# Loading the first pair's x in runs of two pixels, transposing it in 64x64 tiles, and moving two later transposes ahead of the loop

## The chip, the cores and the metric

The kernel runs on one core of a Trainium2 chip. The metric is the device time of one execution in microseconds (us). Five engines work side by side: TensorE (PE), VectorE (DVE), ScalarE (ACT), GpSimd (POOL) and SyncE (SP), which here only issues DMA transfers. They wait for each other through semaphores that the kernel names.

## The reference

Input x has 4 images of 64 x 64 pixels with 64 channels, in float32. Two blocks are added to it in turn:

```python
x = x + _L0_conv_ref(_gn(x), W_qkv, b_qkv, rel_pos, W_out, b_out)   # 8x8 windows, shifted by 4, 2 heads
x = x + _L1_conv_ref(_gn(x), Wf, bf, Wg, bg, Wh, bh)                # attention along each row, sigmoid gates
```

`_gn` normalises each image over groups of two channels: mean and variance run over all 4096 pixels of the image. So nothing of the first attention can start on an image before the whole image has been read and its statistics are made. The first block computes q, k and v per window, adds a relative position bias and a mask to the scores, takes the softmax, weighs v and projects. The second one does f, g, h projections, a 64 x 64 sigmoid gate per row, and weighs h.

## The kernel before

Images are handled in two pairs; the channels of the two images of a pair fill the 128 partitions. Each pair has 8 chunks of 8 image rows (512 columns), so there are 16 chunks, numbered 0 to 15; `image` holds all of them, transposed to channels by pixels.

**Start.** SP loads the chunks into eight `x_in` buffers (L284), pixels on partitions, in runs of 64 floats (256 bytes). ACT issues the second image's transfers of the first `SHARED` chunks (L735). For each of the first pair's chunks PE makes four 128x128 transposes (`transpose_x`, L440) into one of four PSUM banks (`xt_bank`), ACT moves the bank to `image` (`move_x`, L742) and DVE makes its statistics (`x_statistics`, L864). The chunk with index 0 comes last (`loaded`), as it needs rows from both ends of the image, and its statistics are read straight from the bank. Between the chunks PE runs matmuls on `ident` (`keep_warm`, L451), whose output nobody reads. DVE's first statistics stand behind a wait for `made`, two masks that POOL builds (L320 to L329).

**Group norm of the first pair.** DVE aggregates (L878), PE averages channel pairs (L447), DVE forms the variance (L887 to L891), waits for `b_qkv_landed` (the small bias loads that POOL issues at L333), scales two biases (L896, L898), waits for ACT's square root (L748) and takes the reciprocal (L900). Then it normalises chunks 0 and 1 (L905), and PE starts on q and k of chunk 0 (`queries_keys`, L477).

**Ahead of the loop.** PE: q, k of chunk 0, transposes of x chunks 9, 10 and 11, scores (L498), values (L515), q, k and values of chunk 1. DVE: sets the columns of ones in `v_bd` (L968), adds the bias to chunk 0's scores (L914) and finds row maxima (L919) in two halves, normalises chunk 2, copies the values of chunk 1 (L980).

**The loop.** Step i on PE: q and k of chunk i+2, then in steps 1 to 3 the transposes of x chunk 12+i, transposed scores of the first half (L526), scores of chunk i+1, transposed scores of the second half, transposed output of chunk i-1 (L555), weighted values (L544), values of chunk i+2, projection of chunk i-1 (L565), weighted values of the second half. In step 0 the transposes of chunk 12 stand behind the second transposed scores, and the first weighted values wait until ACT has moved that chunk out of `o0_bank`. POOL subtracts the row maxima (L413) and normalises chunk i+3 (L378). `X_STATISTICS` says which x chunks' statistics DVE makes in which step: 8, 9, 10, 12 in step 0; 11, 13 in step 1; 14 in step 2; 15 in step 3. At the end of step 3 the second pair's group norm is aggregated, in step 4 its variance is made, and POOL computes 1/sqrt by three Newton iterations of three operations each (`inverse_root`, L385 to L395). Steps 11 and 12 do the same for the first pair's group norm of the second block, and a last one follows for its second pair. After the loop the row attention runs over the 16 chunks.

## Time and profile before

| | us |
|---|---|
| median of 3 runs | 177.8 (177.31 to 179.44) |
| the profiled execution | 177.36 |
| its span, first to last instruction | 175.6 |
| PE busy | 156.1 (89%) |
| DVE busy | 131.3 (75%) |
| ACT busy | 128.9 (73%) |
| POOL busy | 80.4 (46%) |

The 1.8 us between span and time lie outside the instructions. Busy shares are averages over the whole span; the start, the loop and the row attention have different limits, and the change touches only the start and the first steps of the loop, and a computation on POOL. Times in rows are microseconds from the span's start.

### The profile page before, as it was taken

How to read it: one execution, taken by the hardware profiler on the slowest of the kernel's cores; microseconds unless marked ns; L12 is line 12 of the kernel's file. 1: busy time of each engine (PE TensorE's matmuls, PEld its weight loads, DVE VectorE, ACT ScalarE, POOL GpSimd, SP SyncE). 2: the span in 40 equal slices, each digit the busy share in tenths (PEclk: the TensorE clock that was granted, in tenths of full speed). 3: DMA queues.
4: the chain of work that ended last, by engine and by line, in shares of the span. 5: the costliest groups of instructions: out<-in, count | busy, mean ns of one | idle time of the engine just before them, and what ended most of it. 6: DMA issues, size and time to landing. Idle time of an engine off the chain costs nothing.

```text
span 175.6 us, 8307 instructions
## 1 busy us (share of the span) xinstructions
PE 156.1 (89%) x3632; PEld 119.3 (68%) x3632; DVE 131.3 (75%) x310; ACT 128.9 (73%) x226; POOL 80.4 (46%) x157
## 2 busy tenths in 40 slices
PE   4768858999998899999999998897879999999980
PEld 4747746778767677777777785675557877878760
DVE  0447698899899898889888996985777666676541
ACT  2454886789787679787978776766956999999940
POOL 8999553653665964575457468534001400000000
PEclk9999999999999999999999999999999999999996
DMA  6997940000000000000000000000002533534443
GB/s 140 215 173 173 228 90 9 17 6 0 4 4 4 0 4 4 4 0 4 6 4 4 0 4 4 0 4 0 4 4 64 121 97 93 123 77 117 117 97 92
DMA packets 35765, 9.25 MB, mean 53 GB/s; under 512 B 35697, under 2 KB 35697, under 8 KB 35729
## 3 DMA queue, kind: packets, MB, share of 16 engines
q1 hardware_dynamic: 33296, 8.08, 21.6%
q10 hardware_dynamic: 2112, 0.52, 1.6%
q8 instruction: 29, 0.48, 1.2%
q0 software_dynamic: 320, 0.12, 0.4%
q14 instruction: 8, 0.06, 0.1%
HBM read 4.52 MB, written 4.19 MB: 50 GB/s over the span
## 4 chain that ended last, share of the span: by engine, by line
PE 62%; DVE 17%; POOL 7%; SPq 3%; issue 3%; DMA 3%; ACT 2%; DVEq 0%; POOLq 0%
PE s_bank L498 8%; PE pt_bank L526 8%; PE qk_bank L477 6%; PE o_bank L544 6%; PE pt_bank L683 5%; PE pt_bank L670 5%; PE o_bank L627 4%; PE qk_bank L643 4%; DVE scores_s L914 4%; POOL scores_s L413 3%; SPq L284 3%; PE s_bank L657 3%; PE s_bank L515 3%; DVE row_max L919 3%; PE pt_bank L565 3%
## 5 line engine op out<-in xcount | busy, mean ns | idle before, releaser
L413 POOL TENSOR_TENSOR scores_s<-scores_s,row_max 128x512 f32<-128x512 f32 x32 | 33.0, 1050 | 37.3 <-DVE row_max L919 37.3
L914 DVE TENSOR_TENSOR scores_s<-s_bank,score_bias 128x512 f32<-128x512 f32 x32 | 20.7, 685 | 10.7 <-PE s_bank L498 10.7
L777 ACT ACTIVATE probs_t<-pt_bank 128x512 f32<-128x512 f32 x32 | 19.1, 596 | 10.5 <-PE pt_bank L526 10.5
L526 PE MATMUL pt_bank<-ident,scores_s 128*128 128x128 f32 x128 | 20.7, 285 | 4.3 <-POOL scores_s L413 4.3
L544 PEld LDWEIGHTS o_bank<-v_bd,probs_t 128*64 128x64 f32 x512 | 17.6, 137 | 9.0 <-issue 7.9
L762 ACT ACTIVATE k_bd<-qk_bank,bias_k_bd,head_mask 128x512 f32<-128x512 f32 x30 | 23.3, 782 | 0.0
L544 PE MATMUL o_bank<-v_bd,probs_t 128*64 128x66 f32 x512 | 21.9, 228 | 0.7 <-ACT image L742 0.7
L526 PEld LDWEIGHTS pt_bank<-ident,scores_s 128*128 128x128 f32 x128 | 13.5, 140 | 11.6 <-POOL scores_s L413 8.6
L919 DVE TENSOR_REDUCE row_max<-scores_s 128x8 f32<-128x512 f32 x32 | 20.4, 676 | 0.1
L1019 DVE COPY y_out<-pt_bank 128x512 f32<-128x512 f32 x16 | 11.1, 691 | 11.0 <-PE pt_bank L683 10.2
L758 ACT ACTIVATE q_t<-qk_bank,bias_qs 128x512 f32<-128x512 f32 x15 | 10.3, 687 | 11.6 <-PE qk_bank L477 11.5
L477 PE MATMUL qk_bank<-xn,w_qkv_bd 64*64 64x256 f32 x256 | 17.5, 388 | 1.3 <-DVE xn L905 1.3
L378 POOL TENSOR_SCALAR xn<-image,rstd,shift 128x32 f32<-128x32 f32 (+1 forms) x39 | 18.5, 488 | 0.0
L498 PE MATMUL s_bank<-k_bd,q_t 64*64 64x128 f32 x512 | 17.6, 275 | 0.2 <-issue 0.2
L938 DVE SCALAR_TENSOR_TENSOR image<-pt_bank,bias_o,image 128x256 f32<-128x256 f32 (+2 forms) x48 | 15.9, 386 | 2.1 <-PE pt_bank L565 2.1
L770 ACT ACTIVATE v_bd<-s_bank 64x512 f32<-64x512 f32 x28 | 16.8, 599 | 0.6 <-PE s_bank L515 0.3
L821 ACT ACTIVATE f_bd<-o_bank,bias_f_bd,batch_mask 128x256 f32<-128x256 f32 x28 | 14.3, 560 | 2.3 <-PE o_bank L627 1.5
L498 PEld LDWEIGHTS s_bank<-k_bd,q_t 64*64 64x64 f32 x512 | 13.9, 133 | 2.6 <-issue 2.4
L927 DVE TENSOR_TENSOR o_tok<-o_bank,rec_sum 128x256 f32<-128x256 f32 x32 | 13.6, 424 | 1.1
L826 ACT ACTIVATE g_bd<-o_bank,bias_fg 32x256 f32<-32x256 f32 x28 | 13.1, 466 | 0.7
L1011 DVE TENSOR_TENSOR h_tok<-qk_bank,bias_h 128x512 f32<-128x512 f32 x16 | 11.0, 689 | 2.7 <-PE qk_bank L643 2.6
L830 ACT ACTIVATE gate_t<-s_bank 128x512 f32<-128x512 f32 x16 | 9.6, 597 | 3.3 <-PE s_bank L657 3.0
(109 smaller groups left out, 291.2 us busy)
## 6 DMA issues: line engine op xcount, KB each, us to landing
out_dram<-y_out SPq DMA_DIRECT2D x28, 128.0 KB, 2.4
x_in<-in_x_dram SPq DMA_DIRECT2D x24, 128.0 KB, 3.3
x_in<-in_x_dram ACTq DMA_DIRECT2D x4, 128.0 KB, 4.3
x_in<-in_x_dram SPq DMA_DIRECT2D x8, 64.0 KB, 2.8
out_dram<-y_out SPq DMA_DIRECT2D x8, 64.0 KB, 1.9
rel_run<-in_L_conv_rel_pos_dram POOLq DMA_DIRECT2D x4, 28.2 KB, 5.5
bias_qkv<-in_L_conv_b_qkv_dram POOLq DMA_DIRECT2D x6, 0.2 KB, 2.7
w_qkv_bd<-in_L_conv_W_qkv_dram SPq DMA_DIRECT2D x2, 48.0 KB, 2.9
```

The costliest lines, as they stand in the source:

```text
L378: pool.tensor_scalar(dst, src, rstd[0][:, pair:pair + 1], shift[0][:, pair:pair + 1], ALU.mult, ALU.add).then_inc(xn_ready, 1)
L413: pool.tensor_tensor(p, p, row_max[i % 2][:, half].unsqueeze(2).to_broadcast([P, NW, Q]), ALU.subtract).then_inc(s_shifted, 1)
L477: last = pe.matmul(qk_bank[half * HALF:(half + 1) * HALF, b, t * HT:(t + 1) * HT], w_qkv_bd[rows, t, rows], xn[i % 2][rows, half * HT:(hal ...
L498: last = pe.matmul(by_window[b * Q:(b + 1) * Q, half, n // 2, n % 2], q_t[i % 2][rows, b, n], k_bd[i % 2][rows, b, n], start=True, stop=True)
L526: last = pe.transpose(pt_bank[:, half, n * P:(n + 1) * P], scores_s[i % 2][:, half, 2 * n:2 * n + 2].rearrange("p w2 k -> p (w2 k)"), iden ...
L544: last = pe.matmul(by_window[t2 * Q:(t2 + 1) * Q, :, b, h], probs_t[i % 2][:, half, t2 * HEADS + h, b * Q:(b + 1) * Q], v_bd[i % V_BUFS][: ...
L762: act.activation(k_bd[i % 2][:, :, :, h], qk_bank[:, :, HT:T].rearrange("p b (w k) -> p b w k", k=Q), ACT.Identity, bias=bias_k_bd[:, h:h ...
L770: act.activation(v_bd[i % V_BUFS][half].rearrange("p b t h w d -> p b (t h) w d")[:, :, :, w2, 0:D], values[half, :, 0:HT].rearrange("p b ...
L777: act.activation(probs_t[i % 2][:, half].rearrange("p t q -> p (t q)"), pt_bank[:, half], ACT.Exp).then_inc(exp_done, 1)
L914: dve.tensor_tensor(scores_s[i % 2][:, half].rearrange("p (t2 w) k -> p t2 (w k)", t2=2), s_bank[:, half].rearrange("p (t2 x) -> p t2 x", ...
L919: dve.tensor_reduce(row_max[i % 2][:, half], scores_s[i % 2][:, half], AX_X, ALU.max).then_inc(max_ready, 1)
L938: dve.scalar_tensor_tensor(out=into, in0=of, scalar=bias_o[:, :], in1=into, op0=ALU.add, op1=ALU.add).then_inc(x1_done, 1)
```

## The change

It does these things:

1. The first pair's x is read through `x_twos`: a partition holds two neighbouring pixels, so that a run is 128 floats (512 bytes) in place of 64. The bytes are the same, and so is the number of transfers. `SHARED` goes from 4 to 6: ACT issues six transfers and SP twelve for the first pair.
2. `transpose_twos` turns such a chunk with 16 matmuls of 64x64 against `ident`, each writing every other column of a bank. A chunk now takes two banks (two halves of 256 columns), so there are three such pairs of banks, `x_banks`, and PE waits for the chunk three before in place of four before. ACT's move and the last chunk's statistics read two banks. `keep_warm` and the first group norm's matmul write other banks.
3. x chunks 12 and 13 are transposed ahead of step 0, into `s_bank`, after a wait for `s_moved`; 14 and 15 follow in steps 1 and 2. Steps 0 and 3 have no such transposes. ACT's moves follow them. `X_STATISTICS` has 8 and 9 ahead of the loop, then 10, 11, 12 in step 0, 13, 14 in step 1, 15 in step 2.
4. The columns of ones in `v_bd` are set by POOL, after `gn_scaled`. DVE normalises chunk 2 before it finds the second half's row maxima of chunk 0.
5. A Newton iteration on POOL has two operations in place of three, and one operation ahead of the three iterations makes -0.5 times the variance.

```diff
-    SHARED = 4
+    SHARED = 6
+    LATE = 2
+    x_twos = x.rearrange("b (g r) (w e) c -> b (r w) g (e c)", r=SHIFT, e=2)
...
-        gn_bank = ((qk_bank[:, 0], o0_bank), (o0_bank, o0_bank))
+        gn_bank = ((o1_bank, o0_bank), (o0_bank, o0_bank))
+        x_banks = (pt_bank, qk_bank, s_bank)
...
-            return xt_bank[i % 4] if i < CHUNKS - LOADS else o0_bank
+            if i < CHUNKS - LOADS:
+                return xt_bank[i % 4]
+            return s_bank[:, i - CHUNKS + LOADS] if i < CHUNKS - LATE else o0_bank
...
-        X_STATISTICS = {0: (ROWS, ROWS + 1, ROWS + 2, ROWS + 4), 1: (ROWS + 3, ROWS + 5), 2: (ROWS + 6,), 3: (ROWS + 7,)}
+        X_STATISTICS = {0: (ROWS + 2, ROWS + 3, ROWS + 4), 1: (ROWS + 5, ROWS + 6), 2: (ROWS + 7,)}
...
+                of, into = (x_twos, twos(i)) if i < ROWS else (x_rows, x_in[i % SLOTS])
+                for dram, sbuf in pieces(of, into, i // ROWS, loaded(i) % ROWS, (0,) if i < SHARED else (0, 1)):
...
             pool.wait_ge(gn_scaled, 1)
+            pool.wait_ge(v_cleared, V_BUFS)
+            pool.wait_ge(bias_step, BIAS_STEPS)
+            for u in range(V_BUFS):
+                for w2 in range(2):
+                    part = v_bd[u][w2 * HALF:(w2 + 1) * HALF].rearrange("p b t h w d -> p (b t h) w d")
+                    pool.memset(part[:, :, w2, D:DS], 1.0).then_inc(ones_set, 1)
+            pool.wait_ge(ones_set, 2 * V_BUFS)
...
+                pool.tensor_scalar(root_half[:, :], root_var[:, :], -0.5, None, ALU.mult).then_inc(root_step, 1)
                 for k in range(NEWTON):
...
+                    pool.tensor_scalar(root_err[:, :], y, y, root_half[:, :], ALU.mult, ALU.mult).then_inc(root_step, 1)
+                    pool.wait_ge(root_step, at + 2 * k + 4)
+                    pool.tensor_scalar(y, root_err[:, :], 1.5, y, ALU.add, ALU.mult).then_inc(gn_rooted if k == NEWTON - 1 else root_step, 1)
...
+            def transpose_twos(i):
+                pe.wait_ge(x_landed[i], transfers(loaded(i) % ROWS))
+                for g in range(2):
+                    for e in range(2):
+                        for m in range(2):
+                            for half in range(2):
+                                b, rows = (m + half) % 2, slice(half * HALF, (half + 1) * HALF)
+                                by_column = x_banks[i % 3][b * C:(b + 1) * C, half, 0:HT].rearrange("c (g x e) -> c g e x", g=2, e=2)
+                                last = pe.matmul(by_column[:, g, e], twos(i)[rows, g, b, e * C:(e + 1) * C], ident[rows, rows],
+                                                 start=True, stop=True)
+                last.then_inc(xt_done, 1)
...
             for i in range(ROWS):
-                if i >= 4:
-                    pe.wait_ge(xt_moved, i - 3)
-                transpose_x(i)
+                if i >= 3:
+                    pe.wait_ge(xt_moved, i - 2)
+                transpose_twos(i)
                 keep_warm(1)
...
             values(1)
+            pe.wait_ge(s_moved, 2)
+            for i in range(CHUNKS - LOADS, CHUNKS - LATE):
+                transpose_x(i)
             for i in range(CHUNKS - 2):
...
-                if 0 < i < LOADS:
+                if 0 < i <= LATE:
                     pe.wait_ge(o_ready, 2 * i - 1)
-                    transpose_x(CHUNKS - LOADS + i)
+                    transpose_x(CHUNKS - LATE + i - 1)
...
                     pe.wait_ge(v1_moved, 4)
-                    transpose_x(CHUNKS - LOADS)
-                if i < LOADS:
-                    pe.wait_ge(xt_moved, CHUNKS - LOADS + i + 1)
+                if 0 < i <= LATE:
+                    pe.wait_ge(xt_moved, CHUNKS - LATE + i)
...
-            dve.wait_ge(v_cleared, V_BUFS)
-            for u in range(V_BUFS):
...
+            x_statistics(ROWS)
+            x_statistics(ROWS + 1)
             dve.wait_ge(bias_step, BIAS_STEPS)
             add_bias(0, 0)
             find_max(0, 0)
             add_bias(0, 1)
-            find_max(0, 1)
             dve.wait_ge(v_done, 1)
             normalize(2)
+            find_max(0, 1)
+            dve.wait_ge(v_cleared, V_BUFS)
             dve.wait_ge(v_done, 2)
```

## Rows read from the trace of the kernel before

**Rows 1.** The page: busy time, share of the span and instructions

```profile
PE 156.1 (89%) x3632; PEld 119.3 (68%) x3632; DVE 131.3 (75%) x310; ACT 128.9 (73%) x226; POOL 80.4 (46%) x157
```

**Rows 2.** The chain that ended last, in order: start us, us, what

```profile
7.27 4.56 DMA x_in<-in_x_dram
```

**Rows 3.** Busy time in a stretch, all engines; last: clock, DMA share, GB/s

```profile
2.80:11.80 9.00, 7.06 (x44) 6.16 (x43) 3.34 (x6) 4.65 (x7) 8.93 (x16) 1.00 1.32 222
```

**Rows 4.** Timeline of the start: start us, us, engine, line, operation, [idle before]

```profile
0.81 9.65 SPq L284 DMA_DIRECT2D x_in<-in_x_dram  x14
6.86 1.87 DVE L864 BATCH_NORM_STATS2 stats<-image 128x6 f32<-128x512 f32 x3
13.90 0.70 DVE L864 BATCH_NORM_STATS2 stats<-o_bank 128x6 f32<-128x512 f32 x1
16.01 0.15 DVE L896 TENSOR_SCALAR bias_qs<-bias_qkv 128x1 f32<-128x1 f32 x1
```

**Rows 5.** By line: x and b_qkv transfers (min/median/max ns, first and last start)

```profile
L284 SPq DMA_DIRECT2D x_in<-in_x_dram x32: 438/507/1163, 0.8 to 21.1; - x32
DMA to landing us min/median/max: 2.1/3.2/6.0
...
L333 POOL DMA_DIRECT2D bias_qkv<-in_L_conv_b_qkv_dram x6: 541/554/561, 9.4 to 12.0; - x6
DMA to landing us min/median/max: 2.4/2.7/3.3
...
L318 POOL DMA_DIRECT2D rel_run<-in_L_conv_rel_pos_dram x4: 559/570/830, 2.4 to 4.4; - x4
DMA to landing us min/median/max: 5.0/5.5/5.6
```

**Rows 6.** By line and timeline: small and full tiles on PE

```profile
L515 PE MATMUL pt_bank<-w_qkv_bd,xn x32: 216/218/218, 21.6 to 22.1; 64*64 64x64 f32 x32
21.63 0.67 PE L515 MATMUL pt_bank<-w_qkv_bd,xn 64*64 64x64 f32 x32
```

**Rows 7.** Timeline ahead of the loop and in step 0

```profile
24.01 0.69 DVE L919 TENSOR_REDUCE row_max<-scores_s 128x8 f32<-128x512 f32 x1
24.20 1.44 ACT L762 ACTIVATE k_bd<-qk_bank,bias_k_bd,head_mask 128x512 f32<-128x512 f32 x2
24.61 1.65 DVE L905 TENSOR_SCALAR xn<-image,group_mean,rstd 128x448 f32<-128x448 f32 x3
26.31 1.09 PE L477 MATMUL qk_bank<-xn,w_qkv_bd 64*64 64x256 f32 x16 [0.55 <-DVE xn L905]
29.99 0.69 PE L544 MATMUL o_bank<-v_bd,probs_t 128*64 128x66 f32 x16 [0.69 <-ACT image L742]
31.85 1.09 PE L477 MATMUL qk_bank<-xn,w_qkv_bd 64*64 64x256 f32 x16
```

**Rows 8.** Timeline of steps 2, 4, 5 and 13: PE's waits

```profile
38.24 1.09 PE L477 MATMUL qk_bank<-xn,w_qkv_bd 64*64 64x256 f32 x16
53.16 0.36 PE L447 MATMUL o_bank<-mean_var,pair_avg 128*128 128x3 f32 x2 [0.45 <-DVE mean_var L881]
59.44 0.66 PE L526 MATMUL pt_bank<-ident,scores_s 128*128 128x128 f32 x4 [0.54 <-POOL scores_s L413]
...
108.08 0.66 PE L526 MATMUL pt_bank<-ident,scores_s 128*128 128x128 f32 x4 [0.54 <-POOL scores_s L413]
```

**Rows 9.** The chain in steps 4, 6 and 7: one Newton iteration, PE's steady step

```profile
55.11 0.36 POOL root_err L391
...
56.12 0.35 POOL root_err L391
...
58.12 0.26 POOL shift L400
...
64.44 1.02 PE qk_bank L477 x16
...
70.40 1.02 PE qk_bank L477 x16
```

More of the change, by code:

```diff
@@ L282, in _ @@
                     sp.wait_ge(xt_done, i - SLOTS + 1)
-                for dram, sbuf in pieces(x_rows, x_in[i % SLOTS], i // ROWS, loaded(i) % ROWS, (0,) if i < SHARED else (0, 1)):
+                of, into = (x_twos, twos(i)) if i < ROWS else (x_rows, x_in[i % SLOTS])
+                for dram, sbuf in pieces(of, into, i // ROWS, loaded(i) % ROWS, (0,) if i < SHARED else (0, 1)):
                     sp.dma_start(sbuf, dram).then_inc(x_landed[i % SLOTS], 16)
@@ L798, in _ @@
             move_k(1, 1)
+            for i in range(CHUNKS - LOADS, CHUNKS - LATE):
+                move_x(i)
             for i in range(CHUNKS - 2):
```

43 lines of the change are left out of this document (22 added, 21 removed).

## Prediction

> **What bounds the kernel now.** I read the page's busy line first: PE is busy 89% of the span, the others 73% and less [rows 1]. That is an average. The change works on the first 32 us and on a few places of the loop, so I then followed the chain of waits through them, and the timeline beside it for what else ends there.
>
> *Start.* The chain runs through SP's issues and the x transfers until 11.83 (7.27 + 4.56) [rows 2]. The window from 2.8 to 11.8 moved 222 GB/s with all DMA engines busy throughout (share 1.32) [rows 3]. The last chunk's statistics end at 14.60 (13.90 + 0.70) on DVE [rows 4]. A second limit is close behind: DVE could not begin before 6.86, when POOL's masks were ready, and its first three took 1.87, 0.62 each [rows 4]. Eight back to back would end at 6.86 + 8 x 0.65 = 12.06. A third is quite off the chain: at 16.01 DVE uses `bias_qkv` [rows 4], whose last transfer POOL issued at 12.0 and which landed 2.4 to 3.3 later, the early ones of the six last, those issued while x was still streaming [rows 5]. So that data was there at 14.4 to 15.3, just ahead of its use.
>
> *Loop.* A plain step lasts 5.96 (64.44 to 70.40) and is all PE [rows 9]. A step with a transposed x chunk lasts 6.39 (31.85 to 38.24) [rows 7, 8]: 0.43 more. In step 4 PE waits 0.45 for DVE's aggregate, and in steps 5 and 13 (the ones that follow the two Newton roots) 0.54 each for POOL [rows 8].
>
> **The change part by part.**
>
> *x loads and 64x64 tiles.* No row of this trace has a 512-byte run, so I bound it: if the DMA engines' time goes with bytes, the 9.0 us of streaming stay; if it goes with packets, of which there are half, they become 4.5. Then SP's issues bind: 12 at 0.507 plus 0.05 between is 6.7, from 0.81 to 7.5 [rows 4, 5]; the last lands 2.1 to 3.2 later, 9.6 to 10.7, where the last one now lands about 13. A transposed chunk took four large matmuls; now 16 small ones. The nearest row is L515, 32 of the same 64x64 tile shape in 0.67, 21 ns each [rows 6]: 16 take 0.34 plus the drain, no more than 0.5. PE then has about 0.3 less per chunk, none of it on the chain unless DMA still sets it. ACT's moves and DVE's statistics have as many elements as before. If the last chunk lands by about 11.2, DVE's back-to-back statistics decide, at 12.06; 1.7 us of the 9 are enough for it. Then everything up to the variance moves by 2.5, and `bias_qs` could start at 13.5. It can't: `b_qkv_landed` stands ahead of it, POOL's issues are where they were (POOL was busy 8.93 of those 9.00 us [rows 3]), and the queues are now busy with the second pair's x while they land, so I take the value of transfers issued in a busy stretch, 3.1 of the 2.4 to 3.3: 12.0 + 3.1 = 15.1 in place of 16.01. Gain 0.9; the bounds are 0.3 (PE's part alone, loads no faster) and 1.6 (landing 2.4). ACT issues two more transfers and its table load moves 1.1 later, to about 5.4, just where its first move stands. The weights' transfers, behind SP's x loads, also come earlier and are not waited for.
>
> The Trainium skill (DMA: Bandwidth & Descriptors, Specifications) gives 512 B as the least transfer at line rate, with a read-modify-write below it. By its 358 GB/s per core, the 2.1 MB would take an estimated 5.9 us. By that the loads are off the path, and the sum is the one with the wait for `bias_qkv`; by bytes alone it would be 0.6 larger.
>
> *Ahead of the loop.* All in times of before, start gain aside. DVE normalises chunk 2 straight after the second `add_bias` (at 24.01) in place of after the row maxima (at 24.61) [rows 7], so q and k of chunk 2 can start at 25.7 for 26.31 [rows 7]; ACT's k of chunk 1 ends at 25.64 and just permits it. PE's transposes of x 12 and 13 (1.1 us) fall from 24.0 to 25.1, where PE stood idle. The ones in `v_bd` (0.80 on DVE) go to POOL, which waits until 23.46 anyway, and DVE makes two statistics in the place (1.3), ending at 21.8, before the scores arrive at 21.97. Then step 0: ACT has 1.2 of moves more before its exponentials, but none later; PE no longer waits for ACT's move of x 12, 0.69 [rows 7], nor makes its four transposes (0.45). Following each queue: scores of chunk 1 to 27.75, transposed second half to 28.3, weighted values from 28.3 (29.99 before), values of chunk 2 wait for DVE's `add_bias` until 29.3, the second weighted values end at 30.5. So step 1 starts at 30.5 in place of 31.85 [rows 7]: gain 1.35. If ACT's queue is later than I draw it, the least is what PE sheds in step 0, 0.45; with no stall at all it is 1.35 + 0.6 for `add_bias`, 1.9.
>
> *Steps 1 to 5.* Steps 1 and 2 keep one transpose each. Step 3 loses one: 0.43. The last x statistics are made in step 2, so DVE reaches the aggregate 0.62 earlier [rows 4], so PE's wait of 0.45 goes [rows 8].
>
> *Newton.* An iteration takes 1.01 (55.11 to 56.12) [rows 9]. The operation with two pointers takes 0.36, the one with a constant and a pointer, as L400, 0.26; with about 0.08 behind each, an iteration becomes 0.78. Three save 0.69, the added multiplication costs 0.2 to 0.3: 0.45. In step 5, with DVE's 0.61 earlier too, all of PE's 0.54 goes, 0.5 counted; in step 13, 0.45. The third root stands in the row attention, where the chain has nothing of POOL: nothing.
>
> *The sum.* 0.9 + 1.35 + 0.43 + 0.45 + 0.5 + 0.45 = 4.1, from 177.36, the time of the profiled execution: **173.3 us**. That execution stands 0.4 below the median of the runs shown, inside their spread, so I leave the forecast there. Its own range, with the start's 0.3 to 1.6 and some 0.5 at the loop's entry, is 172.3 to 174.4.
>
> **The rivals.**
>
> 1. *The bias loads land much later.* `rel_run`, on the same POOL queue, took 5.0 to 5.6 to land at 2.4 to 4.4, when two x queues had their backlog [rows 5]. Should `bias_qkv` take 5.3 with the second pair's x streaming, it lands at 17.3 and the start loses 1.3 for the 0.9 gained: 173.3 + 2.2 = 175.5. Against it: 28 KB each there, 0.2 KB here, and its own six landed in 3.3 at most.
> 2. *No wait for the bias at all* (it lands, or is used, earlier than I read): the start gains the full 2.5, 173.3 - 1.6 = 171.7.
> 3. *The loads are no faster:* start 0.3, time 173.9. Twice as long a run would have to cost twice.
> 4. *The entry to the loop gives only PE's own 0.45,* because ACT's two moves ahead of the first exponentials make every later product late: 174.2.
> 5. *Slower: the small tiles do not overlap.* One such matmul takes 218 ns alone [rows 6]; 16 in a row are 3.5 us a chunk, 28 for the eight in place of the 9, and the time is near 190. It decides from about 1.2 us a chunk (75 ns a matmul): eight from 5.4 then end at 15.0, and each 0.1 more adds 0.8 to the time, so that 1.8 us a chunk eats the whole gain. For it speaks that the writes step over every other column, which no row here does; against it that L515's tiles alternate in the same manner and take 21 ns.
>
> The Trainium skill (PSUM — Partial Sum Buffer, Specifications) says that a non-contiguous access pattern slows matmuls significantly, PSUM's lines being 8 bytes. No row shows it. Were it a factor of two on L515's pace, an estimated 0.7 us a chunk, it would stay hidden; it is why rival 5 has a chance at all.
>
> **How the numbers follow.** Forecast 0.58, rival 1 0.10, rival 2 0.08, rival 3 0.09, rival 4 0.10, rival 5 0.05. About 2% (3.6 us, so below 174.2) is what can be told from no change. The forecast's range lies below it but for its last part (0.50 of 0.58 faster), rival 2 is faster, rival 3 mostly (0.07), rival 4 on the line (0.04): 0.69 faster. The rest but rival 5, 0.27, is within 2%, with 0.04 slower and 0.01 of rival 5 hidden. The range that leaves out no more than 2 in 10 takes in rivals 3 and 4, and reaches toward 1 and 2: 172.0 to 175.2.
>
> **What the profile would show.** Right: x transfers done by 11, DVE's eight statistics without a gap from 6.9 to about 12, a DVE idle of over 1 us ahead of L896 put down to the `bias_qkv` transfer; 16 small matmuls in 0.5 or less; the weighted values of step 0 with no wait on ACT's move; step 3 at 5.96; no wait of PE for POOL in steps 5 and 13; 0.78 per Newton iteration. Wrong: gaps between statistics that wait for transfers (rival 3), L896 after 16 (rival 1), PE idle in step 0 behind ACT's exponentials (rival 4), chunks over 1 us apart on PE with no wait (rival 5).

## The result and the profile after

| | before | after |
|---|---|---|
| median of 20 runs, us | 178.93 (177.31 to 181.18) | 176.78 (175.17 to 178.38) |
| the profiled execution | 177.36 | 176.95 |
| its span | 175.6 | 175.1 |

The ratio of the times is 0.988 (95% interval 0.985 to 0.9906), a gain of 2.2 us where 4.1 were forecast; 176.78 lies above the range of 172.0 to 175.2. (The ratios here and below leave out disturbed executions and the medians don't, so the two can differ, most of all for pair_only, whose ratio counts 5 of its 12 executions.)

The page and the window of the start, after:

```profile
PE 159.8 (91%) x3856; PEld 121.6 (69%) x3856; DVE 130.6 (75%) x304; ACT 128.7 (73%) x226; POOL 80.6 (46%) x157
...
q8 instruction: 31, 0.51, 1.2%
```

```profile
2.80:11.80 9.00, 8.77 (x212) 7.22 (x211) 3.54 (x6) 4.54 (x7) 8.92 (x16) 1.00 1.07 252
```

PE has 3856 matmul instructions for 3632 [rows 1], and in the start it is now busy 8.77 of 9.00 us for 7.06 [rows 3]. That is the first thing to see: an engine that waited for transfers no longer does. The loads did become faster (252 GB/s for 222, share of the DMA engines 1.07 for 1.32), but PE has no room to use it. PE's timeline of the start, after (start us, us, instruction, count, [idle before it and for whom]):

```profile
2.49 2.08 PE L483 MATMUL o_bank<-ident 128*128 128x128 f32 x8 [2.49 <-POOL ident L327]
4.50 1.13 PE L472 MATMUL pt_bank<-ident,x_in 64*64 64x64 f32 x32
5.56 0.79 PE L483 MATMUL o_bank<-ident 128*128 128x128 f32 x2
6.28 0.69 PE L472 MATMUL qk_bank<-ident,x_in 64*64 64x64 f32 x32
...
10.76 0.69 PE L472 MATMUL s_bank<-ident,x_in 64*64 64x64 f32 x32
11.39 0.49 PE L483 MATMUL o_bank<-ident 128*128 128x128 f32 x2
11.80 0.38 PE L472 MATMUL pt_bank<-ident,x_in 64*64 64x64 f32 x9
13.32 0.57 PE L472 MATMUL pt_bank<-ident,x_in 64*64 64x64 f32 x23 [1.13 <-issue]
13.83 0.49 PE L483 MATMUL o_bank<-ident 128*128 128x128 f32 x2
14.24 0.69 PE L472 MATMUL qk_bank<-ident,x_in 64*64 64x64 f32 x32
...
17.46 1.06 PE L483 MATMUL o_bank<-ident 128*128 128x128 f32 x8
19.17 1.09 PE L509 MATMUL qk_bank<-xn,w_qkv_bd 64*64 64x256 f32 x16 [0.65 <-DVE xn L947]
```

Three things stand in it. A chunk's 16 matmuls are 32 instructions, 0.69 us, and with the warming matmul (two instructions) a chunk follows the other in 1.04 (10.76 to 11.80). The first ones run at half that pace: eight on `ident` take 2.08 at 2.49 and 1.06 at 17.46. And in the middle of chunk 6 PE stops for 1.13 us and waits for no semaphore. DVE's statistics, which sat behind transfers before, now sit behind PE and ACT, and `bias_qs` comes 1.58 after them (17.45 - 15.87) with no wait for `bias_qkv`. DVE's timeline, after:

```profile
14.58 0.69 DVE L906 BATCH_NORM_STATS2 stats<-image 128x6 f32<-128x512 f32 x1 [1.74 <-ACT image L781]
15.19 0.68 DVE L906 BATCH_NORM_STATS2 stats<-qk_bank 128x6 f32<-128x512 f32 x1
...
17.45 0.15 DVE L938 TENSOR_SCALAR bias_qs<-bias_qkv 128x1 f32<-128x1 f32 x1
```

The last statistics end at 15.87; before it was 14.60 [rows 4]. The first q and k start at 19.17; in before's trace they start at 17.94.

Ahead of the loop and in step 0, PE's timeline of after, which answers to [rows 7]:

```profile
25.26 1.09 PE L459 MATMUL s_bank<-ident,x_in 128*128 128x128 f32 x8 [0.39 <-DVE scores_s L956]
...
27.01 1.09 PE L509 MATMUL qk_bank<-xn,w_qkv_bd 64*64 64x256 f32 x16 [0.22 <-ACT k_bd L804]
...
29.87 0.69 PE L578 MATMUL o_bank<-v_bd,probs_t 128*64 128x66 f32 x16
30.76 0.69 PE L549 MATMUL s_bank<-w_qkv_bd,xn 64*64 64x64 f32 x32 [0.20 <-DVE scores_s L956]
31.39 0.69 PE L578 MATMUL o_bank<-v_bd,probs_t 128*64 128x66 f32 x16
32.00 1.09 PE L509 MATMUL qk_bank<-xn,w_qkv_bd 64*64 64x256 f32 x16
```

The weighted values no longer wait for ACT's move, and the 0.20 behind `add_bias` is the wait that the prediction drew. From the first q and k to step 1 it is 12.83 (32.00 - 19.17) for 13.91 (31.85 - 17.94): 1.08 gained.

Steps 4, 5 and 13, PE's timeline, and POOL's root, after, for [rows 8, 9]:

```profile
50.76 1.09 PE L509 MATMUL qk_bank<-xn,w_qkv_bd 64*64 64x256 f32 x16
...
52.44 0.35 PE L479 MATMUL o_bank<-mean_var,pair_avg 128*128 128x3 f32 x2
...
57.07 1.09 PE L509 MATMUL qk_bank<-xn,w_qkv_bd 64*64 64x256 f32 x16
58.45 0.65 PE L560 MATMUL pt_bank<-ident,scores_s 128*128 128x128 f32 x4 [0.28 <-POOL scores_s L432]
...
106.83 0.66 PE L560 MATMUL pt_bank<-ident,scores_s 128*128 128x128 f32 x4 [0.27 <-POOL scores_s L432]
```

```profile
54.37 0.24 POOL L409 TENSOR_SCALAR root_half<-root_var 128x1 f32<-128x1 f32 x1
54.71 0.34 POOL L412 TENSOR_SCALAR root_err<-rstd,root_half 128x1 f32<-128x1 f32 x1
55.16 0.27 POOL L414 TENSOR_SCALAR rstd<-root_err,rstd 128x1 f32<-128x1 f32 x1
55.53 0.34 POOL L412 TENSOR_SCALAR root_err<-rstd,root_half 128x1 f32<-128x1 f32 x1
```

PE's wait for the aggregate is gone. The wait for POOL went from 0.54 to 0.28 and 0.27. At the point behind the second root (108.08 before, 106.83 after) the change is 1.25 us ahead, and that is the whole ledger of the two traces: start -1.23, entry of the loop +1.08, step 3 +0.43, step 4 +0.46, the roots +0.26 and +0.25.

### The profile page after: what moved, and what is told of

Its sections match the earlier page's. It is cut to its first block, busy times and chain, and to the rows that moved or that the text cites. A ratio compares the mean times of both kernels' runs of the same rounds, so it can differ in the third digit from the quotient of the medians.

```text
span 175.1 us, 8751 instructions
## 1 busy us (share of the span) xinstructions
PE 159.8 (91%) x3856; PEld 121.6 (69%) x3856; DVE 130.6 (75%) x304; ACT 128.7 (73%) x226; POOL 80.6 (46%) x157
## 4 chain that ended last, share of the span: by engine, by line
PE 67%; DVE 15%; POOL 8%; ACT 4%; issue 4%; POOLq 0%
PE s_bank L532 9%; PE pt_bank L560 7%; PE qk_bank L509 7%; PE o_bank L578 6%; PE pt_bank L721 5%; PE pt_bank L708 5%; PE qk_bank L681 4%; PE o_bank L665 4%; DVE scores_s L956 4%; POOL scores_s L432 4%; PE s_bank L695 3%; PE s_bank L549 3%; PE pt_bank L599 3%; PE o_bank L483 3%; PE o_bank L589 2%
## 5 line engine op out<-in xcount | busy, mean ns | idle before, releaser
L980 DVE SCALAR_TENSOR_TENSOR image<-pt_bank,bias_o,image 128x256 f32<-128x256 f32 (+2 forms) x48 | 15.9, 386 | 2.1 <-PE pt_bank L599 2.1
L969 DVE TENSOR_TENSOR o_tok<-o_bank,rec_sum 128x256 f32<-128x256 f32 x32 | 13.6, 424 | 1.1
L868 ACT ACTIVATE g_bd<-o_bank,bias_fg 32x256 f32<-32x256 f32 x28 | 13.1, 466 | 0.7
L906 DVE BATCH_NORM_STATS2 stats<-image 128x6 f32<-128x512 f32 x15 | 10.0, 687 | 3.6 <-ACT image L781 3.6
```

What stands on the lines that cost most here:

```text
L980: dve.scalar_tensor_tensor(out=into, in0=of, scalar=bias_o[:, :], in1=into, op0=ALU.add, op1=ALU.add).then_inc(x1_done, 1)
```

## The experiments

Each is an edit of the kernel before or of the changed one, which is called after. The letters of theories in the expectations are explained where they stand.

### The start: what holds it

**control.** The changed kernel again.

> The changed kernel once more, for a second trace and shared rounds. It lets the others be read against the change on one chip, and shows what of its start repeats. Theory A (PE's pace): the first pair's chunks follow each other every 1.04 us on PE (0.62 for 32 instructions of 64x64, 0.42 for the warming matmul and the change of tile shape), again in this trace. Theory B (instruction supply): the pause of 1.13 us in the middle of chunk 6's matmuls, behind which no semaphore stands, comes again at the same instruction. If it was a chance event of one execution (rival), it is gone or elsewhere. Ratio to the kernel before near 0.988.

Measured: 176.32, ratio 0.9865 (0.9808 to 0.9923). Neither theory repeated as expected. Its profile has no pause in chunk 6, yet its first q and k start at 19.55, since PE stays at half pace longer (1.13 us for the transposes of each of the first four chunks):

```profile
4.50 1.13 PE L472 MATMUL pt_bank<-ident,x_in 64*64 64x64 f32 x32
...
9.86 1.13 PE L472 MATMUL pt_bank<-ident,x_in 64*64 64x64 f32 x32
...
11.64 0.70 PE L472 MATMUL qk_bank<-ident,x_in 64*64 64x64 f32 x32
```

So the late start is not that one pause alone. At half pace a chunk costs 1.79 (4.50 to 6.29), at full pace 1.04. The column of the granted clock reads 1.00 in the windows of the slow stretch, but that figure is no measurement there: the trace's records of the clock begin only at 5.5 us in before, 6.3 in after, 11.7 in control and 14.6 in pair_only (below), with full speed, and these are the times at which PE takes up its full pace. The durations ahead of them, 2.08 for 1.06, are those of the lower of the two levels, 1.2 GHz. The Trainium skill (TensorE: Matmul & The Clock Gate, Part 1) has TensorE begin at 1.2 GHz, and says that how long this lasts differs from run to run; the traces agree that it does.

**full_tiles.** The two-pixel loads stay, but four 128x128 transposes replace the 16 matmuls (channels land in wrong partitions, so the output is not the reference's).

```diff
-                                last = pe.matmul(by_column[:, g, e], twos(i)[rows, g, b, e * C:(e + 1) * C], ident[rows, rows],
-                                                 start=True, stop=True)
+                    for b in range(2):
+                        last = pe.transpose(x_banks[i % 3][:, b, g * P:(g + 1) * P], twos(i)[:, g, b], ident[:, :])
```

> The changed kernel with each of the first pair's chunks transposed by four full 128x128 transposes in place of 64x64 tiles; loads, banks, moves and all else stay. Channels land on the wrong partitions in this run: only its time is meant. Theory A and B alike: without the 512 small instructions the chunks are no longer held by PE, the statistics run until about 12.5 to 13, then the bias transfer decides at about 15, and the start is 2 us shorter: 2 us faster than the change, about 1% more than the ratio of the control. Rival C (the x transfers themselves still set the pace, and PE only looks busy): the same time as the control within 0.5 us, with PE idle waiting for transfers.

Measured: 175.08, ratio 0.9807 (0.9737 to 0.9878). The median is 1.2 us below that of control beside it, but the intervals of the two ratios overlap; the traces are plainer, with the first q and k at 17.88 for 19.17 (after) and 19.55 (control). The start is 1.3 to 1.7 us shorter, for the 2 expected, because now PE waits for transfers again, and this is what the loads give (PE's timeline, then the chain of full_tiles):

```profile
10.81 0.63 PE L468 MATMUL s_bank<-ident,x_in 128*128 128x128 f32 x4 [0.17 <-DMA x_in<-in_x_dram]
...
12.16 0.63 PE L468 MATMUL pt_bank<-ident,x_in 128*128 128x128 f32 x4 [0.49 <-ACT image L776]
...
13.18 0.63 PE L468 MATMUL qk_bank<-ident,x_in 128*128 128x128 f32 x4 [0.17 <-DMA x_in<-in_x_dram]
```

```profile
3.40 7.27 DMA x_in<-in_x_dram
...
13.45 1.31 DVE stats L901 x2
```

The last chunk's transposes start at 13.18, behind a transfer; those of before start at 13.23. The statistics end at 14.76. Its first q and k start at 17.88 for 17.94. In these two traces the two-pixel loads bring the start almost nothing even with nothing in the way: transfers are issued earlier and take longer to land, 7.27 in this chain for 4.56 in [rows 2], and the last one issued at 7.4 lands 5.7 later where before's, issued at 10.0, took 3.1. The packets of the two traces say why: from 2.8 to 11.8 us one of 512 bytes takes 31 ns in the mean, one of 256 bytes 24, so a byte got cheaper by a third, not by half. Over all traces the loads did gain something: the first pair's last transfer landed at 11.8 to 13.2 in the nine with two-pixel loads whose second pair was not held back, and at 13.1 to 13.6 in the nine with one-pixel loads, 0.6 earlier in the mean.

**no_warm.** After without the warming matmul between the chunks.

```diff
                 transpose_twos(i)
-                keep_warm(1)
```

> The changed kernel without the one warming matmul between the first pair's chunks; the small tiles stay. Theory A: PE's chunks follow every 0.65 us as soon as x is there, chunk 7 is done by about 12.3 in place of 14.9 if no pause comes, and the time falls by 1 to 2 us. Theory B alone: the same number of instructions less 32, so the pause stays about where it was (some 1.1 us), and only the rest is won. Rival C (transfers): PE now waits for x, nothing is won.

Measured: 176.97, ratio 0.988 (0.9811 to 0.9949), the first q and k at 20.09. It removed 0.42 us a chunk from PE and brought nothing of the 1 to 2 us expected: PE waited for x from 6.4 to 7.95, and its granted clock was 0.89 in the window from 8 to 10 and 0.50 in the four from there to 18. Its ratio is control's within the intervals: the warming is worth about what it costs.

**hold_second** and **full_hold.** After and full_tiles, with SP's loads of the second pair held back until the first pair has been transposed.

```diff
-                    sp.wait_ge(xt_done, i - SLOTS + 1)
+                    sp.wait_ge(xt_done, max(i - SLOTS + 1, 8))
```

> The changed kernel, but SP issues no transfer of the second pair until all eight chunks of the first are transposed. Theory D (in the runs so far the first pair's last x transfer lands at 13.0 to 13.1, as late as in the kernel before, although its runs are twice as long and SP has issued all by 7.4, because the second pair's transfers, issued from 9 on, share the DMA engines with its tail): the last x transfers land 1 us or more earlier, by 12.0; the PE-bound chunks gain nothing from it, and the second pair's chunks 9 to 11 now come too late, so the time is longer than the control's, by 1 to 3 us. Theory E (the tail is the DMA engines' own pace for the first pair): the last transfer still lands at 12.8 or later. Theory B (instruction supply behind busy queues): any pause of PE around 12 is gone or shorter.

> The run with full tiles (whose first pair is not bound by PE), again with the second pair's transfers held until the first pair is transposed. Its channels land on the wrong partitions as before. Theory D: the last statistics end at 13.5 or earlier in place of 14.74, and the bias transfer becomes the last wait ahead of the reciprocal. Theory E: the last statistics end at 14.5 or later, as without the hold.

Measured: 179.83, ratio 0.9998 (0.9917 to 1.0079), and 177.32, ratio 0.9957 (0.9915 to 0.9999). The first pair's last transfer landed at 12.4 and 12.6, for 13.0 in after and in full_tiles, and the last statistics of full_hold ended at 14.48 for 14.74. That is not the 1 us of theory D, and it lies inside the 11.8 to 13.2 of the traces without a hold, so the second pair's loads delay the first's by half a microsecond at most. Held back they come late themselves, and the time is lost there, as PE's timeline of hold_second shows (full_hold waits 1.62 at the same place):

```profile
18.55 0.63 PE L459 MATMUL pt_bank<-ident,x_in 128*128 128x128 f32 x4 [2.29 <-DMA x_in<-in_x_dram]
```

**few_warm.** After, with the warming matmul behind chunks 0 to 2 only.

```diff
                 transpose_twos(i)
-                keep_warm(1)
+                if i < 3:
+                    keep_warm(1)
```

> After, with the single matmul pair on ident kept behind chunks 0, 1 and 2 only and left out behind 3 to 7. It computes everything. Theory (PE's own work a chunk, 1.04 us at full pace and 1.79 at half pace, sets the start): the later chunks follow each other in 0.63 us (1.1 at half pace), the last x transfer at about 13.0 becomes the limit, the last statistics end at 14.5 to 14.9 and the first q and k start at 17.8 to 18.2, whatever PE's pace in the first microseconds; about 1 us faster than after, near 175.5, ratio to before 0.980 to 0.984. Rival (the loads or the statistics set after's start): first q and k at 19.2 or later, ratio 0.987.

Measured: 175.86, ratio 0.9816 (0.976 to 0.9872): the ratio is the one expected, and the lowest of the complete versions with the two-pixel loads, though its interval overlaps that of control. Its profiled execution did not show the expected start, though (19.34), for the reason of the next group:

```profile
10.90 0.46 PE L472 MATMUL pt_bank<-ident,x_in 64*64 64x64 f32 x15 [0.30 <-DMA x_in<-in_x_dram]
12.99 0.46 PE L472 MATMUL pt_bank<-ident,x_in 64*64 64x64 f32 x17 [1.64 <-issue]
```

```profile
12.00:16.00 4.00, 2.93 (x57) 0.74 0.81 173
16.00:20.00 4.00, 3.81 (x22) 0.50 0.80 175
20.00:24.00 4.00, 3.74 (x81) 0.91 0.76 151
```

(The second fence is the window view of few_warm, PE alone: busy time, granted clock, DMA share, GB/s.) Chunks 4 and 5 follow in 0.5 to 0.7 us as reckoned and PE waits for a transfer again; then it stops for 1.64 us without a semaphore, and the clock falls to half behind the stop.

**after_two_warm** and **before_two_warm.** A second warming matmul pair behind each chunk, in either kernel.

> After, with two pairs of warming matmuls in place of one behind each of the first pair's chunks; nothing they write is read. Theory: PE is the bound of the start there, so each of seven pairs is paid in full, 0.27 us at full pace and 0.53 at half: the first q and k start 1.9 us or more after after's 19.17, at 21 to 23, ratio to before 1.00 to 1.02. Rival (DMA sets the start): 19.2 to 19.5, ratio 0.987.

> The kernel before with the same second pair of warming matmuls behind each of the first pair's chunks. Theory: its chunks wait for transfers by 0.2 to 0.7 us each, which takes the 0.27 in; the first q and k start at 18.0 to 18.5, ratio 1.000 to 1.003. If PE's work counts in before too, they start near 20 and the ratio is 1.01.

Measured: 176.69, ratio 0.9884 (0.9839 to 0.9929); and 178.83, ratio 1.0031 (0.9994 to 1.0067). The second is as expected (q and k at 18.30). The first is a miss: 19.58 for the 21 to 23 expected, and the time of after. The chunks do follow 1.27 us apart for 1.04 (11.02 to 12.29), so PE's own work is paid, but the pause of 1.13 us is gone. That speaks for a limit other than PE's work in the middle of chunk 6.

**wide_tiles.** After with eight matmuls of 128x64 a chunk, complete; one bank a chunk, banks and waits as before.

```diff
-                                last = pe.matmul(by_column[:, g, e], twos(i)[rows, g, b, e * C:(e + 1) * C], ident[rows, rows],
-                                                 start=True, stop=True)
+                        for b in range(2):
+                            last = pe.matmul(by_column[b * C:(b + 1) * C, g, e], twos(i)[:, g, b, e * C:(e + 1) * C], ident[:, :],
+                                             start=True, stop=True)
```

> After, with its transposes of the first pair made by eight matmuls of 128x64 (all 128 partitions in, 64 channels out, 128 columns in steps of two) in place of sixteen of 64x64; a chunk then fits one bank, so the banks, keep_warm's target and the waits are those of before. The result is complete. Theory (PE's instructions a chunk set after's start, 32 of them in 0.62 to 0.69 and 1.04 from chunk to chunk): 16 instructions a chunk, 0.5 to 0.6 if the two column halves overlap; the last statistics end at 14.5 to 14.9 and the first q and k start at 17.8 to 18.1, as in full_tiles; ratio to before 0.98. Rival: the halves do not overlap, a chunk takes 1.1 to 1.2 us and the start is that of after or later, ratio 0.987 to 0.992.

Measured: 178.13, ratio 0.9977 (0.9934 to 1.002), q and k at 20.56. It is the duration of the rival, 1.09 us a chunk, but not its reason. The two column halves do overlap: 16 instructions of 128 columns take 1.09, as long as eight full 128x128 ones of 128 columns (1.06 at 17.46 in after). What the expectation had wrong is the count: eight such pairs stand against four full transposes. With the warming matmul a chunk lasts 1.44.

```profile
8.38 1.09 PE L470 MATMUL o_bank<-ident,x_in 128*64 128x128 f32 x16
9.40 0.49 PE L481 MATMUL s_bank<-ident 128*128 128x128 f32 x2
9.82 1.09 PE L470 MATMUL o_bank<-ident,x_in 128*64 128x128 f32 x16
```

It is also the plainest test of PE as the bound: 0.4 us more a chunk with the same loads, 1.4 us more at the first q and k than in after and 1.0 more than in control, and its ratio lies above control's with no overlap. (Seven times 0.4 is 2.8; after spends 1.13 of it in its pause and 0.23 waiting for ACT, and wide_tiles has neither there.)

### The pause without a semaphore

Counting PE's records (weight loads, matmuls and waits, in order of time) up to each pause of PE that no semaphore explains gives this:

```
kernel            PE record   last before -> next    record mod 256
after                449         11.97 -> 13.32          193
few_warm             449         11.14 -> 12.99          193
no_warm              449         12.67 -> 13.77          193
after_pad            449         12.24 -> 13.44          193
rows_pair            449         23.77 -> 25.84          193
rows_pad             449         23.42 -> 25.29          193
prelude_only         449         23.79 -> 25.37          193
before_two_warm      449         23.69 -> 25.34          193
before_warm         5825        145.76 -> 146.29         193
wide_tiles          6849        159.22 -> 159.96         193
before_again        7105        167.12 -> 167.94         193
full_tiles          7361        167.47 -> 167.88         193
```

They all stand at one record in 256. (It is one line a kernel, with repeats left out.) The instruction queue of the page (q8) moves packets of 16 KB. In after's trace one such packet runs from 10.65 to 11.84, after PE had passed record 193 at 7.6; in before's, one runs from 22.5 to 23.5, after record 193 at 18.6. In every trace the first such packet starts behind record 193, by 0.5 (before_warm) to 5.6 us (before_two_warm). So it looks as if the next 256 instructions are moved only once PE is within the ones before, while x and y are moved too, and where PE paused for them they are in use 1.4 to 1.7 us after the packet ends. In the loop 256 instructions last some 6 us, nothing else is moved, and there is no such pause; in the row attention they last about 4 us while y is written, and there are several. The 64x64 tiles put 28 matmul instructions more into each chunk, and 28 weight loads, which brings record 449 from 23.6, where PE of before stood idle anyway, to the middle of the start. The Trainium skill (Runtime: NRT & Kernel Launch, Instruction fetch mechanics) says that an engine refills its instructions in 16 KiB blocks of 256 over a DMA queue of its own, and calls the cost mostly hidden. The block size agrees with both counts here; the cost was hidden in the loop, was 0.8 to 1.6 us of waiting in the start and 1.4 to 1.9 ahead of the loop.

It also explains after_two_warm, where record 449 comes at 13.1 and the block is there at 13.3, and control, which reaches it at 13.87. For the start of after this means two limits of about the same size: PE's work at its pace, and the block that is usable at 13.0 to 13.8.

**after_pad**, **rows_pad** and **rows_again** were to move that boundary by empty instructions ahead of the first matmul.

```diff
+            for _ in range(40):          # 64 in rows_pad
+                pe.nop(nofuse=True)
             keep_warm(4)
```

> After, with 40 empty PE instructions ahead of its first matmul. Theory H: the block boundary moves 40 records earlier in the work, from the 9th instruction of chunk 6 to the last third of chunk 5, so that a pause without a semaphore, if PE gets there before about 13, stands at record 449 again but at chunk 5, and lasts longer (1.5 to 2.5 us); the first q and k start 0.3 to 1 us later than in after, 19.4 to 20.3; ratio 0.990 to 0.994. Rival (a pause for any other reason): it stays in chunk 6 or goes, and the ratio is 0.987.

> rows_pair (parts 3, 4 and 5, the first pair's x as in before) with 64 empty PE instructions ahead of its first matmul, where PE waits for ident anyway. Theory H: PE's instructions come in blocks of 256, a block is only fetched when PE has begun the one before it, and takes 5 to 6 us to come while x or y stream. All pauses of PE without a semaphore over 0.35 us, in the traces so far, stand at PE record 193 plus a multiple of 256. In rows_pair that is record 449, at 23.8 us, asked for at 19.0 and there at 25.8. With 64 more instructions the same block is asked for when PE reaches its old record 129, in the wait for the variance at about 15, and is there before it is needed at about 22.5; the step 1 entry then stands 12.8 to 13.0 us after the first q and k in place of 13.6, and the time falls by 0.7: near 175.4, ratio to before 0.978 to 0.982. Rival (the pause hangs on the x traffic at 24 to 26 us and not on the count): same pause, ratio as rows_again.

> rows_pair once more, beside rows_pad. Both theories: 0.984 to 0.988 and a pause of 1.3 to 2 us at PE record 449, near 24 to 26 us.

Measured: 175.8, ratio 0.9878 (0.982 to 0.9936); 174.96, ratio 0.9832 (0.978 to 0.9884); 176.3, ratio 0.9883 (0.9833 to 0.9933). The trace has one PE record more in either padded kernel, a wait at 2.48, not 40 or 64, so the shift that the expectations counted on did not come: after_pad still pauses behind the ninth matmul instruction of chunk 6, with the first q and k at 19.16, and rows_pad, in which the pause was expected to vanish, still has it (PE's timelines of after_pad and of rows_pad).

```profile
12.07 0.38 PE L472 MATMUL pt_bank<-ident,x_in 64*64 64x64 f32 x9
13.44 0.57 PE L472 MATMUL pt_bank<-ident,x_in 64*64 64x64 f32 x23 [0.98 <-issue]
```

```profile
25.39 1.06 PE L459 MATMUL s_bank<-ident,x_in 128*128 128x128 f32 x8 [1.76 <-issue]
```

The one record that was added is a small test all the same. If the pause hung on the place in the work, it would now stand behind 450 records. It stands behind 449 in both, one step earlier in the work: in after the weight load of the next matmul came ahead of the pause and in after_pad it comes behind, and in rows_pair the wait for x ahead of chunk 12 came before the pause and in rows_pad behind. So the pause goes with the count, which the table says too. A shift of 40 or 64, which would have moved the time, was not made. The ratio of rows_pad, 0.9832, is the 0.983 of its expectation's edge, but the pause stayed, so its time says nothing for the theory, and its interval overlaps that of rows_again.

### The parts alone

**pair_only.** The kernel before with part 1 alone.

> The kernel before with part 1 alone (512-byte runs, 64x64 tiles, their banks). Theory now: the first q and k matmuls start at about 19.2 us as in after, 1.2 us later than in before; ratio 1.005 to 1.010. Rival, the prediction as it stood: a gain of 0.9 us at the start, ratio 0.995. If after's start is late only through PE's pause without a semaphore (1.13 us in after's trace) and this program has none, it starts at 18.0 to 18.3 and the ratio is 1.00.

Measured: median 180.61 for 179.33 of before beside it; ratio 0.9978 (0.9921 to 1.0035). The times spread from 177.05 to 183.35, more than in any other kernel. The median is 1.3 us above before's, and the expected ratio of 1.005 to 1.010 did not come out. Its profiled execution shows the slow end: PE at half pace until 14.5, every chunk 1.79 apart, and the first q and k at 20.92 (PE's timeline of pair_only):

```profile
9.87 1.13 PE L460 MATMUL pt_bank<-ident,x_in 64*64 64x64 f32 x32
...
11.66 1.13 PE L460 MATMUL qk_bank<-ident,x_in 64*64 64x64 f32 x32
...
14.95 0.69 PE L460 MATMUL pt_bank<-ident,x_in 64*64 64x64 f32 x32
```

In the one-pixel kernel the same half pace costs little: in before_two_warm PE keeps it until about 7.7, and the first q and k start at 18.30 for 17.94, since waits for transfers take most of it in. So part 1 alone is at best no gain, and it hands the start over to the moment at which PE gets its full clock.

**rows_pair.** After without part 1 (x loaded and transposed as before, `SHARED` 4).

> The changed kernel with its first part undone: the first pair is loaded in runs of one pixel, four transfers on ACT, transposed by full tiles into four banks, as before. The order ahead of the loop, the statistics' order and the shorter Newton iteration stay. Theory A/B (the first part costs 1.2 us at the first q and k): 1 us or more faster than the control, ratio to the kernel before 0.980 to 0.983. If the first part were a gain in most executions and the trace a poor sample, it would be slower than the control, ratio above 0.99.

Measured: 176.37, ratio 0.9843 (0.9769 to 0.9917); repeated as rows_again. Without part 1 the kernel is as fast as with it (control, beside it, 176.32), not 1 us faster as expected. The first q and k start at 18.29 and 18.00, but record 449 now falls ahead of the loop (PE's timeline of rows_pair):

```profile
25.84 1.09 PE L459 MATMUL s_bank<-ident,x_in 128*128 128x128 f32 x8 [1.85 <-issue]
```

Step 1 stands 13.63 behind the first q and k there, 12.73 in rows_again, whose block came at 20.8 in place of 24.4, and 12.83 in after. Part 1 thus takes a pause away here, and puts one into the start.

**prelude_only.** The kernel before with parts 3 and 4 alone.

> The kernel before with parts 3 and 4 (two transposes ahead of the loop, statistics and the columns of ones moved) and neither the two-pixel loads nor the shorter Newton iteration. Theory: prelude and step 0 1.1 us, step 3 0.43, step 4 0.46, of the two traces: 2.0 us faster than before, ratio 0.989, step 1 at about 30.8 after a start at 18.0. Rival, from the sum of the prediction: 1.35 + 0.43 + 0.45 = 2.2. If the two transposes also keep the granted clock from falling ahead of the loop, as eight matmuls there did in before_warm (0.994 at least in 12 executions, where before had 0.989 or less in 11 of 35), no execution of it shows a clock of 0.989 or less.

Measured: 176.34, ratio 0.9875 (0.9835 to 0.9915): the whole gain of the change, from these two parts. None of its 10 executions shows a granted clock of 0.989 or less.

**root_only.** The kernel before with part 5 alone.

> The kernel before with part 5 alone (two operations to a Newton iteration). By the two traces PE's transposes behind the second root move 0.26 and 0.45 us: 0.5 us faster in all, ratio 0.997. Rival, by the prediction's sum: 0.5 + 0.45 = 0.95 us, ratio 0.995; the trace tells them apart by PE's waits for POOL in steps 5 and 13 (before 0.54 each) and by an iteration of 0.78 for 1.01.

Measured: 178.79, ratio 0.9979 (0.993 to 1.0028). The 0.5 us lie inside the interval; the traces of before and after give 0.26 and 0.25. In root_only's own trace step 5 lasts 6.31 for 6.57 in before: the same 0.26, without DVE's lead.

**before_again** and **before_warm.** The kernel before once more, and with eight warming matmuls where PE stands idle ahead of the loop.

```diff
             values(1)
+            pe.wait_ge(s_moved, 2)
+            keep_warm(8)
```

> The kernel before once more, for a second trace. Its profiled execution took 177.36 us, but its median over 20 runs is 178.93. Theory F (PE pauses behind which no semaphore stands, at the places where its instructions are fetched while x or y transfers run, add 1 to 2 us in a usual execution, and the first trace happened to have none): this trace shows one or more such pauses, in the first 30 us or after 130, and none in the loop between, where the DMA queues are idle; its first q and k start within 0.5 us of 17.94. Rival: no pause, and the difference lies in slower instructions or outside the span.

> The kernel before, with a wait of PE for s_moved and eight matmuls on ident (into s_bank) in the stretch ahead of step 0 where PE otherwise stands idle. Nothing else changes. Theory G: usual executions of the kernel before lose 1 to 2 us at the entry to the loop, because the granted clock falls to about 0.5 to 0.6 after PE's idle stretch at 24 to 26 us (as in before_again's trace), and the profiled execution of before was one that kept it. By that this kernel is 0.5 to 1.5 us faster than before (ratio 0.991 to 0.997), and its trace shows a granted clock of 1.0 from 26 to 30 us and step 1 at about 32 us. Rival: the fall of the clock has nothing to do with that idle stretch; ratio 1.000 within its interval.

Measured: 179.38, ratio 1.004 (0.9982 to 1.0098); and 178.96, ratio 1.0016 (0.9979 to 1.0053). The trace of before_again differs from the first trace of before (the window view, PE: busy time, clock, DMA share, GB/s):

```profile
24.00:26.00 2.00, 0.66 (x4) 1.00 0.12 22
26.00:28.00 2.00, 1.57 (x16) 0.62 0.08 9
28.00:30.00 2.00, 2.00 (x37) 0.53 0.07 9
```

PE stood idle, the granted clock fell, and step 1 began at 33.64 for 31.85, 1.8 us later. In 12 of the 35 executions of before beside it the clock of the whole was 0.989 or less (the expectation of prelude_only has 11); with the warming matmuls in none of 12, and the time stayed within 0.4 us all the same. So the fall is real and did not come with the matmuls, but it doesn't make the typical execution of before slow. The expected 0.5 to 1.5 us were not there, and before_again's only pause without a semaphore over 0.3 us is the one of 0.7 in the table, at 167 us and not in its start.

## Why the prediction was wrong

The measured time is 3.5 us above the forecast. The base from which the forecast started is 1.6 of it, the gain the other 1.9. In the traces, where terms can be told apart, the gain is 1.25 for 4.1, and 2.1 of the 2.8 missing are one term.

*x loads and 64x64 tiles: predicted +0.9, measured -1.23 in the profiled executions.* The step that failed is "16 take 0.34 plus the drain, no more than 0.5 ... none of it on the chain". I read L515's count of 32 as 32 matmuls; it is 16 matmuls of two instructions each, where a full transpose is one (x4 a chunk in full_tiles). The row was there, its time too: 32 in 0.67 [rows 6] is what a chunk's transposes take, 0.69. The Trainium skill (TensorEngine Tiling (Array Packing), Gotcha 2: Feature Incompatibilities) says that column tiling excludes transpose mode for fp32, which fits the doubled count. The second mistake in it was to hold PE's chunk against 1.2 us without its warming matmul (0.42) and at full pace only: 1.04 at full and 1.79 at half pace is just where rival 5 said that the size decides ("from about 1.2 us a chunk", "1.8 us a chunk eats the whole gain"). Rival 5 was the right mechanism for another reason: the tiles do overlap, and the output in steps of two costs nothing that shows (0.69 for [rows 6]'s 0.67), but there are twice as many instructions. The third piece, the block of instructions at record 449, was in no step.

*The loads: "the last lands 9.6 to 10.7".* Wrong as well. full_tiles took PE out of the way and the last chunk was there at 13.0. This is rival 3, no gain from the loads, and full_tiles bears it out, with 0.06 at the first q and k for its 0.3. The wait for `bias_qkv`, on which the term's 0.9 and rivals 1 and 2 rested, never came up, since DVE was too late for it. It would have been longer than the 15.1 reckoned: the last of these transfers landed at 15.9 in after, and at 15.2 to 17.3 in all nine traces with two-pixel loads and no hold, for 14.8 in before. With DVE in time, `bias_qs` could have started 0.1 earlier in after, not 0.9.

*Ahead of the loop: +1.35 predicted, +1.08 measured.* The order of events is the one drawn. Chunk 2's q and k gained 0.53 for 0.6, with 0.22 behind ACT's k of chunk 1, and the second half of `add_bias` let the values of chunk 2 start at 30.76 where the drawn times (shifted by the later start of 1.23) give 30.5. Rival 4, 0.45 only, is out. rows_again got 1.18 and full_tiles 1.24.

*Steps 3 and 4: +0.43 and +0.45 predicted, +0.43 and +0.46 measured.* Right.

*The roots: +0.5 and +0.45 predicted, +0.26 and +0.25 measured.* The iteration takes 0.82 for the 0.78 predicted (54.71 to 55.53), the added operation 0.34 with its gap for 0.2 to 0.3: 3 x 0.19 - 0.34 leaves 0.23. To this the prediction added "DVE's 0.61 earlier too". That time was counted twice. The root starts from PE's averaging matmul, and what DVE's lead gave is the removed wait of step 4, by which the use of the root moves as well: from that matmul to the wait's end it is 6.28 before (53.16 to 59.44) and 6.01 after (52.44 to 58.45). The mechanism was right and the size was not; root_only, which has no such lead, gained the same 0.26 in step 5.

*The sum against the median.* The traces are 1.25 us apart behind the second root, and 0.41 us at the end: the row attention, which the change doesn't touch, took 1.42 us longer in after's profiled execution (first to last transposes of y, 129.35 to 169.73 before, 128.11 to 169.91 after). Over all traces of this case that stretch lasted from 40.4 to 42.5 us, whatever the kernel, and pauses at the block boundaries are among what differs. The profiled execution of before had the shortest, and the full clock at the entry of the loop. The forecast started from it, at 177.36, saying that it lay "inside their spread"; the median of 20 is 1.6 higher. That step failed too: the 4.1 us were taken from a base that was too low, and from 178.93 they would have given 174.8. On the other side the measured gain, 2.2 us, is more than the 1.25 that the traces show. What makes up the other 0.9 us was not settled; the clock's fall in some executions of before is a part at most.

The chances had 0.69 on faster by over 2% and 0.27 on within 2%. The latter came out.

## What to carry to other kernels

Compare an added operation with the engine's whole period, as instructions and not as calls: take the count from a row that has the same shape and type, add what stands between (warming matmuls, waits), and price it at half pace too when it runs in an engine's first microseconds. When several terms follow one late engine, let each wait be cashed once: a lead that ends one wait is not there for the next. And when a kernel's instructions are increased in a stretch with heavy transfers, count where the multiples of 256 fall; a slow start may be one boundary.

## What the runs showed of the hardware

- Pauses of PE with no semaphore, 0.3 to 1.9 us, stand behind record 193 + 256 k of PE in every trace that has one, and only while x or y are moved; one record more ahead of them moved them one record earlier in the work.
- TensorE took its full pace between 5.5 and 14.6 us of the span, for nearly the same work from 2.5 us on; the profile has no clock record ahead of that and prints 1.00. At half pace eight full matmul instructions took 2.08 for 1.06, and 32 of 64x64 1.13 for 0.69.
- Packets of 512 bytes took 31 ns for 24 of 256 bytes, under the same sixteen busy engines: 252 GB/s for 222, and over nine traces of each the last transfer landed 0.6 us sooner in the mean (12.7 for 13.4).
- 64x64 matmuls with an output in steps of two floats ran at the pace of contiguous ones (0.69 and 0.67 us for 32); 128x64 ones in two column halves overlapped too, 16 in 1.09 us where eight of 128x128 took 1.06.
- An empty instruction repeated 40 or 64 times on PE left one record, a wait.
